# Four tokens' expert choice packed into one digit on TensorE, and the merged expert stage's first loads in another order

## The chip, the cores and the metric

The kernel runs on one core of one Trainium2 chip. The metric is the device time of one execution, in microseconds (us); the median of several runs counts. The engines are PE (TensorE), DVE (VectorE), ACT (ScalarE), POOL (GpSimd) and SP (SyncE). SP and ACT issue the plain loads and stores, POOL the indirect ones.

## What is computed

Two transformer layers over 8 sequences of 1024 tokens with 256 features. Each layer is attention, then a mixture-of-experts feed-forward part, each with a layer norm ahead of it, one behind it and a residual. What matters here is the first layer's expert part:

```
scores = sigmoid(x @ router.T)                     # 8192 tokens, 64 experts
top_idx = top_k(scores + bias, 6)                  # six experts for each token
each expert keeps the first CAP = 96 tokens that chose it, in token order
out = scatter-add over experts of weight * (gelu(x_e @ w1[e]) @ w2[e])
out = out + gelu(x @ sw1.T) @ sw2.T                # shared expert, all tokens
```

## The kernel before

The program is a row of stages with a barrier between them: qkv, softmax attention, projection with routing (`phase_project_route`, names `prj_...`), the merged stage with the shared expert and the 64 experts (`phase_shared_and_experts`, names `moe_...`), then the second layer's three stages. Within a stage each engine runs its own list of instructions, and semaphores join them. All matrix products with split operands use a high and a low part, three products for one.

**Projection stage.** 16 blocks of 512 tokens go through a software pipeline of four steps (a, b, c, d), a block one step further in each turn. Step a divides the attention sums (`att`, L976) and splits them (`ah`, `al`). Step b is the projection on PE (24 products into `y_ps`), its variance on DVE, the scaled copy `yn` on ACT. Step c adds the residual, takes its variance, normalizes (`xn`, L1071), turns it with PE and splits it (`xh`, `xl`). Step d computes the logits (24 products into `l_ps`), the sigmoid (`sc`, L1060), and on DVE the six highest (`choose`, ending in `mask`, 128 tokens x 4 x 64 experts of 0 and 1). PE then turns `mask` with four transposes into `r_ps` (64 experts x 512 tokens, L1142), ACT copies it to `rt` (L1095), and SP stores it into `chosen` (64 x 8192 floats in DRAM, 2 MB in all, L894). Behind it SP stores the normalized rows with their weights (L898).

**Merged stage.** DVE has to find, for each expert, the first 96 tokens that chose it. It loads `chosen` as 128 rows (two halves of the tokens for each of 64 experts, 4096 floats a row, two loads issued by ACT at L1435). `pack` makes one digit of four tokens (three strided operations, L1362 and L1364) and a key from digit and position (L1365, L1366). `largest` then takes the 96 largest keys in twelve rounds of MAX8 and MATCH_REPLACE8 over 1024 keys; the two halves are joined (SP moves one half to the other's partitions, `moved`), `unpack` gives token numbers, and a third `largest` leaves the list `first` (L1404). PE turns the list (L1506), DVE makes `slots` of it, and POOL can gather the experts' tokens.

Meanwhile PE works on the shared expert: 44 pieces (`ALONE`) ahead of the list, the rest between the experts. It starts when the first weights are split (`w_split`) and the first block of x (`xh`, `xl`) is loaded. ACT makes the high part of both shared weights (`w1h`, `w2h`, L1438), DVE the low part (`split`, L1381), POOL the low part of the hidden values of the first six blocks (`hl`, L1325). DVE's order is split of w1, wait for the choice, `pack`, split of w2, `largest`. SP issues in this order: w1f, x of block 0, w2f, x of block 1, then the weights of the first six experts (12 loads of 128 KB), and then what `follow` asks for.

```
split(0, w1h, w1l, w1f)
e.wait_ge(choice_loaded, 32)
e.wait_ge(iotas_ready, 2)
pack()
split(1, w2h, w2l, w2f)
largest(val[:], key[:])
```

Of the kernel before, what the change touches and what calls it, by code (L numbers as in the profile page):

```python
# [8 lines left out]
ALU = mybir.AluOpType  # L9
# [5 lines left out]
N = B * T  # L15
NH, HD = 16, 16
P = 128
KC = C // P
BLK = 512
# [7 lines left out]
E1, K1, F1, SF1 = 8, 4, 128, 512  # L27
XW = C + E0
EPS = 1e-5

# [680 lines left out]
def identity(e, step, ident):  # L711
    step(e.memset(ident[:], 0.0))  # L712
    step(e.affine_select(out=ident[:], in_=ident[:], compare_op=ALU.not_equal, fill=1.0, base=0,  # L713
                         pattern=[[-1, ident.shape[0]]], channel_multiplier=1))
# [39 lines left out]
def phase_project_route(nc, layer, o_d, rden_d, x_d, wp_d, rw_d, rb_d, yb_d, xo_d, xh_d, xl_d, xg_d, rt_d):  # L754
# [7 lines left out]
    with Phase(nc, f"prj{layer}") as ph:  # L762
# [29 lines left out]
        ssum = ph.sb("ssum", [P, TPB])  # L792
        rt = ph.sb("rt", [E, 2, BLK])
        t_ps = ph.ps("t_ps", [P, KC, BLK])
        y_ps = ph.ps("y_ps", [P, TPB, C])
        l_ps = ph.ps("l_ps", [P, TPB, E])
        r_ps = ph.ps("r_ps", [E, BLK])
        if layer == 1:
# [61 lines left out]
        with nc.Block() as block:  # L860
# [62 lines left out]
            def _(e):  # L923
                step = Chain(e, pool_chain)
                identity(e, step, ident)
                step(e.memset(mhalf[:], -0.5))
                e.sem_inc(pe_consts, 1)
# [177 lines left out]
            def _(e):  # L1105
# [11 lines left out]
                def stages(a, b, c, d):  # L1117
# [21 lines left out]
                    if d is not None:  # L1139
                        e.wait_ge(choice_ready, 1)  # L1140
                        for t in range(TPB):
                            i = e.transpose(r_ps[:, t * P:(t + 1) * P], mask[:, t], ident[:])  # L1142
                        i.then_inc(choice_turned, 1)
                        take(e, (choice_ready, 1))
# [7 lines left out]
def phase_shared_and_experts(nc, xh_d, xl_d, s1_d, s2_d, mt_d, sh_d, acc0_d, acc1_d, xg_d, w1_d, w2_d):  # L1152

    HALF = N // 2
    PACK = 4
    GROUPS = HALF // PACK
    WORD = 2 ** PACK
    ROUNDS = CAP // 8
# [24 lines left out]
    with Phase(nc, "moe") as ph:  # L1183
# [12 lines left out]
        zero = ph.sb("zero", [DUMMY, XW])  # L1196
        chosen = ph.sb("chosen", [P, HALF])
        bits = ph.sb("bits", [P, GROUPS])
# [64 lines left out]
        with nc.Block() as block:  # L1263
            @block.sync
            def _(e):
# [20 lines left out]
                e.dma_start(w1f[:], s1_d).then_inc(w_loaded[0], 16)  # L1286
                load(0)
                e.dma_start(w2f[:], s2_d).then_inc(w_loaded[1], 16)
                load(1)
                for n in range(SETS):  # L1290
                    load_experts(n)
# [60 lines left out]
            def _(e):  # L1352
# [7 lines left out]
                def pack():  # L1360
                    member = chosen[:].rearrange("p (g i) -> p g i", i=PACK)
                    step(e.scalar_tensor_tensor(bits[:], member[:, :, 0], 2.0, member[:, :, 1], ALU.mult, ALU.add))  # L1362
                    for i in range(2, PACK):
                        step(e.scalar_tensor_tensor(bits[:], bits[:], 2.0, member[:, :, i], ALU.mult, ALU.add))  # L1364
                    step(e.scalar_tensor_tensor(key[:], bits[:], 0.0, early[:], ALU.is_gt, ALU.mult))  # L1365
                    step(e.tensor_tensor(key[:], key[:], bits[:], ALU.add))  # L1366
# [16 lines left out]

                split(0, w1h, w1l, w1f)
                e.wait_ge(choice_loaded, 32)
                e.wait_ge(iotas_ready, 2)
                pack()
                split(1, w2h, w2l, w2f)
                largest(val[:], key[:])
# [43 lines left out]
            def _(e):  # L1433
                for i in range(2):
                    e.dma_start(chosen[i * E0:(i + 1) * E0], mt_d[:, i * HALF:(i + 1) * HALF]).then_inc(choice_loaded, 16)  # L1435
                for n, (high, full) in enumerate(((w1h, w1f), (w2h, w2f))):
# [1282 lines left out]
def build(nc, x, w_attn, w_proj, router0, bias0, w1, w2, sw1, sw2, w_qkv, bqk, bv, w_out, b_out, router1, bias1,  # L2719
          gate, up, down, s_gate, s_up, s_down, out):  # L2720

    def dram(name, *shape):
        return nc.dram_tensor(name, shape, fp32, kind="Internal").ap()
# [9 lines left out]
    rows = dram("expert_rows", N + DUMMY, XW)  # L2733
    chosen = dram("chosen", E0, N)
    shared = dram("shared", N, C)
# [66 lines left out]
```

## Time and profile before

| | |
|---|---|
| median of 3 runs | 3302.39 us (3301.63 to 3307.78) |
| the profiled execution's own time | 3321.07 us |
| its span, first to last instruction | 3319.4 us |
| mean granted TensorE clock | 0.908 |
| busy: PE, DVE, ACT, POOL | 2858.0, 2207.0, 1602.5, 730.4 us |
| projection stage | about 1122 to 1396.8 us of the span |
| merged stage | 1396.8 to about 1722 us |

The rows were read from one profiled execution; times are us from its first instruction. A product's duration includes the depth of the pipeline, so two in a row start closer together than they last. In a table by stretches, the granted clock 1.00 is the higher of the engine's two levels (2.4 GHz), 0.50 the lower (1.2 GHz).

### The profile page before, as it was taken

How to read it: one execution, taken by the hardware profiler on the slowest of the kernel's cores; microseconds unless marked ns; L12 is line 12 of the kernel's file. 1: busy time of each engine (PE TensorE's matmuls, PEld its weight loads, DVE VectorE, ACT ScalarE, POOL GpSimd, SP SyncE). 2: the span in 40 equal slices, each digit the busy share in tenths (PEclk: the TensorE clock that was granted, in tenths of full speed). 3: DMA queues.
4: the chain of work that ended last, by engine and by line, in shares of the span. 5: the costliest groups of instructions: out<-in, count | busy, mean ns of one | idle time of the engine just before them, and what ended most of it. 6: DMA issues, size and time to landing. Idle time of an engine off the chain costs nothing. (4 is left out here: it accounts for less than half of the span.)

```text
span 3319.4 us, 59131 instructions
## 1 busy us (share of the span) xinstructions
PE 2858.0 (86%) x19969; PEld 2057.9 (62%) x19969; DVE 2207.0 (66%) x6121; ACT 1602.5 (48%) x2398; POOL 730.4 (22%) x877
## 2 busy tenths in 40 slices
PE   7849999999999577578856777999399999999998
PEld 6734444444444266467755564556288888888887
DVE  5548999999999278593327773434466666666664
ACT  3313777777777444343315553445244444444443
POOL 0021222222222133236754431222000000000000
PEclk9877999999999766689988997889699999999999
DMA  7996656666664278647868986543343434333241
GB/s 199 254 200 90 115 112 105 111 113 112 114 112 84 89 251 288 213 159 205 220 163 249 299 267 221 172 152 114 126 110 81 96 96 89 102 82 109 74 98 45
DMA packets 429959, 489.03 MB, mean 147 GB/s; under 512 B 92880, under 2 KB 310000, under 8 KB 429552
## 3 DMA queue, kind: packets, MB, share of 16 engines
q1 hardware_dynamic: 419072, 470.52, 55.3%
q0 software_dynamic: 10240, 14.16, 2.4%
q10 hardware_dynamic: 496, 2.42, 0.3%
q8 instruction: 85, 1.39, 0.2%
q14 instruction: 66, 0.54, 0.1%
HBM read 280.34 MB, written 206.10 MB: 147 GB/s over the span
## 5 line engine op out<-in xcount | busy, mean ns | idle before, releaser
L545 ACT ACTIVATE att_pr<-att_e_ps 128x1024 f32<-128x1024 f32 (+2 forms) x640 | 567.2, 938 | 202.2 <-PE att_e_ps L597 202.2
L573 PE MATMUL att_m_ps<-att_ks,att_qs 63*128 63x512 f32 (+3 forms) x1536 | 465.7, 433 | 46.7 <-PEq L39 38.3
L507 DVE CUSTOM_DVE_ANT_0 att_kept<-att_m_ps,att_causal 128x256 f32<-128x256 f32 (+3 forms) x1024 | 448.5, 488 | 47.9 <-DVEq L39 21.9
L573 PEld LDWEIGHTS att_m_ps<-att_ks,att_qs 63*128 63x128 f32 x1536 | 234.1, 189 | 376.8 <-DVE att_mx L510 148.4
L510 DVE TENSOR_REDUCE att_mx<-att_m_ps 128x1 f32<-128x512 f32 x512 | 323.4, 684 | 21.4 <-PE att_m_ps L573 17.4
L486 POOL TENSOR_SCALAR_AFFINE_SELECT att_pr<-att_pr 128x256 f32<-128x256 f32 (+1 forms) x384 | 181.2, 484 | 695.8 <-PEq L588 692.2
L617 PE MATMUL att_o_ps<-att_pr,att_vs 128*32 128x512 f32 (+3 forms) x3072 | 328.9, 501 | 3.0 <-ACT att_pr L545 1.6
L2587 ACT ACTIVATE fin_hh<-fin_hid 128x512 fp32r<-128x512 f32 x192 | 121.4, 632 | 397.9 <-DVE fin_hid L2433 300.0
L597 PE MATMUL att_e_ps<-att_qs,att_ks 64*128 64x512 f32 (+3 forms) x1536 | 269.2, 376 | 5.8 <-ACT att_pr L545 3.2
L2326 POOL TENSOR_TENSOR fin_rs<-fin_ve,fin_mhalf 128x4 f32<-128x4 f32 x48 | 48.4, 1007 | 927.5 <-POOLq L39 927.5
L2429 DVE TENSOR_TENSOR fin_hid<-fin_gate,fin_u_ps 128x512 f32<-128x512 f32 x192 | 131.7, 686 | 136.4 <-ACT fin_gate L2581 82.6
L732 PE MATMUL fin_f_ps<-fin_fhd,fin_hh 128*128 128x256 f32 x768 | 219.5, 286 | 0.2 <-DVE fin_hl L2448 0.2
L732 PE MATMUL fin_f_ps<-fin_fhd,fin_hl 128*128 128x256 f32 x768 | 216.2, 282 | 0.0
L732 PE MATMUL fin_f_ps<-fin_fld,fin_hh 128*128 128x256 f32 x768 | 216.2, 282 | 0.0
L2448 DVE TENSOR_TENSOR fin_hl<-fin_hid,fin_hh 128x512 fp32r<-128x512 f32 x192 | 132.6, 691 | 104.6 <-ACT fin_hh L2587 100.8
L1932 DVE TENSOR_TENSOR lin_am<-lin_a_ps,lin_tri 128x512 f32<-128x512 f32 x128 | 88.5, 692 | 151.2 <-PE lin_a_ps L2015 151.2
L597 PEld LDWEIGHTS att_e_ps<-att_qs,att_ks 64*128 64x128 f32 x1536 | 150.2, 187 | 38.5 <-ACT att_pr L545 15.0
L732 PE MATMUL fin_u_ps<-fin_xh,fin_fhu 128*128 128x512 f32 x384 | 153.0, 398 | 0.0
L732 PE MATMUL fin_g_ps<-fin_xh,fin_fhg 128*128 128x512 f32 x384 | 152.4, 397 | 0.0
L732 PE MATMUL fin_g_ps<-fin_xh,fin_flg 128*128 128x512 f32 x384 | 151.9, 396 | 0.0
L732 PE MATMUL fin_u_ps<-fin_xh,fin_flu 128*128 128x512 f32 x384 | 151.6, 395 | 0.0
L732 PE MATMUL fin_u_ps<-fin_xl,fin_fhu 128*128 128x512 f32 x384 | 151.4, 394 | 0.0
(332 smaller groups left out, 6905.0 us busy)
## 6 DMA issues: line engine op xcount, KB each, us to landing
fin_raw<-weights SPq DMA_DIRECT2D x32, 1024.0 KB, 14.1
att_qs<-q_high SPq DMA_DIRECT2D x128, 128.0 KB, 5.0
att_ks<-k_high SPq DMA_DIRECT2D x128, 128.0 KB, 6.6
attended<-att_ot SPq DMA_DIRECT2D x64, 256.0 KB
acc<-att_zero SPq DMA_DIRECT2D x64, 256.0 KB, 2.2
moe_w<-w SPq DMA_DIRECT2D x128, 128.0 KB
lqk_a<-acc SPq DMA_DIRECT2D x32, 512.0 KB
attended<-lin_ot SPq DMA_DIRECT2D x32, 512.0 KB, 3.5
```

Of the source, the lines that this page charges most:

```text
L486: e.affine_select(out=blk, in_=blk, compare_op=ALU.is_ge, fill=0.0, base=0, pattern=lead + [[1, P]], channel_multiplier=-1).then_inc(maske ...
L507: e.tensor_tensor_reduce(kept[:, n % MBUF, 0:w], m_ps[:, n % MBUF, 0:w], causal[:, BLK - w:], 1.0, -3e38, ALU.add, ALU.max, mx[:, h, at, q ...
L510: e.reduce_max(mx[:, h, at, q:q + 1], m_ps[:, n % MBUF, 0:w], AX.X).then_inc(m_free, 1)
L545: e.activation(out, src, ACT.Exp).then_inc(exp_done, 1)
L573: e.matmul(m_ps[:, (2 * i + n) % MBUF, 0:w], qs[rows, j, p, q * P:(q + 1) * P], ks[rows, j, p, h * BLK:h * BLK + w], start=True, stop=True ...
L597: i = e.matmul(e_ps[:, s % 2, n, m * w:(m + 1) * w], ks[rows, j, p, k * P:(k + 1) * P], qs[rows, j, p, (h + 1) * BLK - w:(h + 1) * BLK], s ...
L617: i = e.matmul(o_ps[32 * hd:32 * hd + 32, BLK - w:BLK], vs[:, j, k, hd * VW:hd * VW + 32], pr[:, u % NPR, hd // 2, hd % 2, 0:w], start=k = ...
L732: i = e.matmul(out, a, b, start=first and n == 0, stop=last and n == len(terms) - 1, **kw)
L1932: e.tensor_tensor(am[:, n % 2, 0:F // 2].rearrange("p (r h) q -> p r h q", h=2), a_ps[:, 0:2, 0:2 * P].rearrange("p r (h q) -> p r h q", h=2),
L2429: product_ = e.tensor_tensor(hid[:, c % 2], gate[:, c % 2], u_ps[:, c % 2], ALU.mult)
L2448: e.tensor_tensor(hl[:, c % 3], hid[:, c % 2], hh[:, c % 3].bitcast(fp32), ALU.subtract).then_inc(hl_ready, 1)
L2587: e.activation(hh[:, c % 3], hid[:, c % 2], ACT.Copy).then_inc(hh_ready, 1)
```

## The change

The projection stage no longer turns the mask; PE multiplies it with a small matrix `digits` (128 tokens x 32 groups, with 8, 4, 2, 1 down each group of four tokens), so that `r_ps` holds one digit for four tokens of an expert. POOL builds `digits` at the start of the stage with a memset and four selects. `r_ps`, `rt`, the store and `chosen` in DRAM become a quarter of their size (0.5 MB in all). In the merged stage the two loads bring the digits straight into `bits` (1024 floats a row), and the three packing operations go away. DVE packs the key ahead of both weight splits. SP waits for the choice and for w1f before it issues w2f, and for block 0's x before it issues the experts' weights.

```diff
--- before.py
+++ after.py
@@ -26,6 +26,8 @@
 CAP = 2 * ((512 * K0 + E0 - 1) // E0)
 E1, K1, F1, SF1 = 8, 4, 128, 512
 XW = C + E0
+PACK = 4
+WORD = 2 ** PACK
 EPS = 1e-5
 
 
@@ -790,11 +792,12 @@
         pick = ph.sb("pick", [P, TPB, 8])
         mask = ph.sb("mask", [P, TPB, E])
         ssum = ph.sb("ssum", [P, TPB])
-        rt = ph.sb("rt", [E, 2, BLK])
+        rt = ph.sb("rt", [E, 2, BLK // PACK])
+        digits = ph.sb("digits", [P, P // PACK])
         t_ps = ph.ps("t_ps", [P, KC, BLK])
         y_ps = ph.ps("y_ps", [P, TPB, C])
         l_ps = ph.ps("l_ps", [P, TPB, E])
-        r_ps = ph.ps("r_ps", [E, BLK])
+        r_ps = ph.ps("r_ps", [E, BLK // PACK])
         if layer == 1:
             ybias = ph.sb("ybias", [P, C])
             y = ph.sb("y", [P, TPB, C])
@@ -923,6 +926,11 @@
             def _(e):
                 step = Chain(e, pool_chain)
                 identity(e, step, ident)
+                step(e.memset(digits[:], 0.0))
+                for n in range(PACK):
+                    step(e.affine_select(out=digits[:], in_=digits[:], compare_op=ALU.not_equal,
+                                         fill=float(2 ** (PACK - 1 - n)), base=-n, pattern=[[-PACK, P // PACK]],
+                                         channel_multiplier=1))
                 step(e.memset(mhalf[:], -0.5))
                 e.sem_inc(pe_consts, 1)
                 step.close()
@@ -1139,7 +1147,8 @@
                     if d is not None:
                         e.wait_ge(choice_ready, 1)
                         for t in range(TPB):
-                            i = e.transpose(r_ps[:, t * P:(t + 1) * P], mask[:, t], ident[:])
+                            cols = slice(t * (P // PACK), (t + 1) * (P // PACK))
+                            i = e.matmul(r_ps[:, cols], mask[:, t], digits[:], start=True, stop=True)
                         i.then_inc(choice_turned, 1)
                         take(e, (choice_ready, 1))
 
@@ -1152,9 +1161,7 @@
 def phase_shared_and_experts(nc, xh_d, xl_d, s1_d, s2_d, mt_d, sh_d, acc0_d, acc1_d, xg_d, w1_d, w2_d):
 
     HALF = N // 2
-    PACK = 4
     GROUPS = HALF // PACK
-    WORD = 2 ** PACK
     ROUNDS = CAP // 8
     NF = SF0 // P
     NB = 2 * B
@@ -1194,7 +1201,6 @@
         hl = ph.sb("hl", [P, 2, NF, BLK], f32r)
         out = ph.sb("out", [P, 2, TPB, C])
         zero = ph.sb("zero", [DUMMY, XW])
-        chosen = ph.sb("chosen", [P, HALF])
         bits = ph.sb("bits", [P, GROUPS])
         early = ph.sb("early", [P, GROUPS])
         key = ph.sb("key", [P, GROUPS])
@@ -1285,8 +1291,11 @@
 
                 e.dma_start(w1f[:], s1_d).then_inc(w_loaded[0], 16)
                 load(0)
+                e.wait_ge(choice_loaded, 32)
+                e.wait_ge(w_loaded[0], 16)
                 e.dma_start(w2f[:], s2_d).then_inc(w_loaded[1], 16)
                 load(1)
+                e.wait_ge(loaded[0], 32)
                 for n in range(SETS):
                     load_experts(n)
                 for k in range(MOVE):
@@ -1358,10 +1367,6 @@
                         step(e.match_replace(src, dst[:, 8 * r:8 * r + 8], src, -1.0))
 
                 def pack():
-                    member = chosen[:].rearrange("p (g i) -> p g i", i=PACK)
-                    step(e.scalar_tensor_tensor(bits[:], member[:, :, 0], 2.0, member[:, :, 1], ALU.mult, ALU.add))
-                    for i in range(2, PACK):
-                        step(e.scalar_tensor_tensor(bits[:], bits[:], 2.0, member[:, :, i], ALU.mult, ALU.add))
                     step(e.scalar_tensor_tensor(key[:], bits[:], 0.0, early[:], ALU.is_gt, ALU.mult))
                     step(e.tensor_tensor(key[:], key[:], bits[:], ALU.add))
 
@@ -1381,10 +1386,10 @@
                     step(e.tensor_tensor(low[:], full[:], high[:].bitcast(fp32), ALU.subtract))
                     e.sem_inc(w_split, 1)
 
-                split(0, w1h, w1l, w1f)
                 e.wait_ge(choice_loaded, 32)
                 e.wait_ge(iotas_ready, 2)
                 pack()
+                split(0, w1h, w1l, w1f)
                 split(1, w2h, w2l, w2f)
                 largest(val[:], key[:])
                 step(e.tensor_scalar(val[:], val[:], 0.0, None, ALU.max))
@@ -1432,7 +1437,7 @@
             @block.scalar
             def _(e):
                 for i in range(2):
-                    e.dma_start(chosen[i * E0:(i + 1) * E0], mt_d[:, i * HALF:(i + 1) * HALF]).then_inc(choice_loaded, 16)
+                    e.dma_start(bits[i * E0:(i + 1) * E0], mt_d[:, i * GROUPS:(i + 1) * GROUPS]).then_inc(choice_loaded, 16)
                 for n, (high, full) in enumerate(((w1h, w1f), (w2h, w2f))):
                     e.wait_ge(w_loaded[n], 16)
                     e.activation(high[:], full[:], ACT.Copy).then_inc(w_high, 1)
@@ -2731,7 +2736,7 @@
     x1 = dram("x1", N, C)
     x1h, x1l = dram("x1_high", *features), dram("x1_low", *features)
     rows = dram("expert_rows", N + DUMMY, XW)
-    chosen = dram("chosen", E0, N)
+    chosen = dram("chosen", E0, N // PACK)
     shared = dram("shared", N, C)
     acc0, acc1 = dram("acc0", N + DUMMY, C), dram("acc1", N + DUMMY, C)
     x2 = dram("x2", N, C)
```

## Rows read from the trace of the kernel before

**Rows 1.** Waits from 1392 to 1500 us: engine, line, awaited; us, times, longest.
```profile
PE moe_h_ps L732 <- DMA moe_xl<-x_low: 23.3, 1, 23.3
...
PE moe_t_ps L1506 <- DVE moe_first L1404: 13.9, 1, 13.9
ACT moe_w2h L1438 <- DMA moe_w2f<-sw: 12.8, 1, 12.8
...
DVE moe_bits L1362 <- DMA moe_chosen<-chosen: 8.4, 1, 8.4
...
DVE moe_first L1357 <- DMA moe_both<-moe_val: 1.3, 1, 1.3
```

**Rows 2.** Timeline around the stages' border: start, us, engine, line, operation, [idle before].
```profile
1391.71 0.47 SPq L894 DMA_DIRECT2D chosen<-prj_rt  x1
...
1396.90 1.20 ACTq L1435 DMA_DIRECT2D moe_chosen<-chosen  x2
...
1401.72 1.06 ACT L1438 ACTIVATE moe_w1h<-moe_w1f 128x1024 fp32r<-128x1024 f32 x1 [10.04 <-DMA moe_w1f<-sw]
...
1412.47 1.97 DVE L1362 SCALAR_TENSOR_TENSOR moe_bits<-moe_chosen 128x1024 f32<-128x1024 f32 x1 [8.43 <-DMA moe_chosen<-chosen]
...
1414.39 0.77 PE L732 MATMUL moe_h_ps<-moe_xh,moe_w1h 128*128 128x512 f32 x1 [23.33 <-DMA moe_xl<-x_low]
1414.47 4.11 DVE L1364 SCALAR_TENSOR_TENSOR moe_bits<-moe_bits,moe_chosen 128x1024 f32<-128x1024 f32 x2
...
1418.61 1.23 DVE L1365 SCALAR_TENSOR_TENSOR moe_key<-moe_bits,moe_early 128x1024 f32<-128x1024 f32 x1
...
1419.87 2.20 DVE L1366 TENSOR_TENSOR moe_key<-moe_key,moe_bits 128x1024 f32<-128x1024 f32 x1
...
1422.11 2.20 DVE L1381 TENSOR_TENSOR moe_w2l<-moe_w2f,moe_w2h 128x1024 fp32r<-128x1024 f32 x1
```

**Rows 3.** DVE's timeline in the merged stage, from the first round to the list.
```profile
1424.44 1.23 DVE L1357 MAX8 moe_val<-moe_key 128x8 f32<-128x1024 f32 x1
...
1455.46 0.21 DVE L1390 TENSOR_SCALAR moe_val<-moe_val 128x96 f32<-128x96 f32 x1
...
1470.32 1.16 DVE L1377 SCALAR_TENSOR_TENSOR moe_left<-moe_bit,moe_left 64x96 f32<-64x96 f32 x1
...
1492.24 0.25 DVE L1404 TENSOR_TENSOR moe_first<-moe_first,moe_left 64x96 f32<-64x96 f32 x1
```

**Rows 4.** Three stretches: us, busy (x) PE, PEld, DVE, ACT, POOL, clock, DMA share, GB/s.
```profile
1398.00:1401.70 3.70, 0.00 (x0) 0.00 (x0) 0.00 (x0) 0.00 (x0) 1.11 (x4) 0.50 1.02 259
1401.70:1412.40 10.70, 0.00 (x0) 0.00 (x0) 1.23 (x1) 1.06 (x1) 0.00 (x0) 0.50 0.99 215
1412.40:1416.00 3.60, 1.61 (x4) 1.35 (x5) 3.50 (x2) 0.44 (x1) 0.00 (x0) 0.50 1.04 394
```

**Rows 5.** POOL's timeline in the merged stage: three of its five bursts.
```profile
1419.40 12.35 POOL L1325 TENSOR_TENSOR moe_hl<-moe_hg,moe_hh 128x512 fp32r<-128x512 f32 x8 [19.81 <-ACT moe_hg L1450]
...
1447.61 5.38 POOL L1325 TENSOR_TENSOR moe_hl<-moe_hg,moe_hh 128x512 fp32r<-128x512 f32 x4 [5.84 <-ACT moe_hg L1450]
...
1470.05 5.37 POOL L1325 TENSOR_TENSOR moe_hl<-moe_hg,moe_hh 128x512 fp32r<-128x512 f32 x4 [5.85 <-ACT moe_hg L1450]
```

**Rows 6.** The tile `r_ps` of the projection stage: PE's instructions, min/median/max ns.
```profile
L1142 PE MATMUL prj_r_ps<-prj_ident,prj_mask x64: 420/421/425, 1190.8 to 1390.6; 128*64 128x128 f32 x64
```

**Rows 7.** Waits of the projection stage, 1200 to 1380 us (13 turns).
```profile
PEld prj_y_ps L732 <- DVE prj_al L1036: 10.3, 12, 0.9
...
ACT prj_xn L1071 <- DVE prj_nmr L750: 2.2, 7, 0.4
```

**Rows 8.** PE alone in one projection turn, two stretches: us, busy (x), clock, DMA, GB/s.
```profile
1206.20:1211.50 5.30, 5.27 (x24) 0.50 0.61 200
1211.50:1214.30 2.80, 2.77 (x26) 1.00 0.98 262
```

**Rows 9.** POOL's last step of the projection stage's setup.
```profile
1125.33 0.10 POOL L926 MEMSET prj_mhalf<- 128x4 f32 x1
```

**Rows 10.** PE's first product of the projection stage.
```profile
1154.30 0.58 PE L732 MATMUL prj_y_ps<-prj_wh,prj_ah 128*128 128x256 f32 x1 [33.46 <-DVE prj_al L1036]
```

## The prediction

> **What bounds the kernel now.** I read the granted clock and the page first, then a table by stages, then the waits of the two stages that the diff touches, and at last their timelines. TensorE is the busiest engine over the span, but what counts is what ends last inside each stage. In the merged stage the waits show it: PE stands still for 13.9 us ahead of the turn of the list (L1506), and it waits there for DVE's last operation on the list, L1404 [rows 1]. So PE had finished its 44 pieces at 1492.5 - 13.9 = 1478.6, and DVE's chain from the choice to the list, which ends at 1492.5, sets when the experts begin [rows 3]. What comes behind it (gathers, 32 pairs, the second layer) hangs on that moment and moves with it.
>
> That chain starts late. DVE's first packing operation waits for the load of the choice until 1412.47, though the load was issued at 1396.90 [rows 1, 2]. PE's first product also waits, for block 0's x, until 1414.39 [rows 2]. While the choice was arriving the DMA engines were full at only 215 GB/s; as soon as it was in, they moved 394 [rows 4].
>
> In the projection stage PE waits in 12 of 13 turns for `al` ahead of the projection, after the transposes of the mask are through [rows 7]; four transposes of 0.42 us are not what ends last there [rows 6].
>
> **The change part by part.** First the loads. The choice shrinks from 2 MB to 0.5 MB. Before its end only w1f (0.5 MB) must flow beside it. In the first stretch 259 GB/s flowed, and w1f was in when ACT copied it at 1401.72 [rows 2, 4]. That is 1.05 MB (of 10^6 bytes), flowing from about 1398: 1398 + 1.05/0.259 = 1402.1 for both; at 215 GB/s it would be 1402.9, at 394 1400.7, but not ahead of w1f's 1401.7. I take 1402.1, since this stretch has the same two streams. So the choice comes 10.4 us earlier.
>
> Then SP. It now stands at a wait until 1402.1, and behind it are queued w2f, block 1's x, the experts' twelve loads and `follow`. Who waits for these? w2f: ACT's `w2h`, then DVE's split, then `largest`. Ahead of it in SP's queue is what is left of block 0's x (1.05 MB). With the choice in, only such loads are left, so I use the 394 of the third stretch: x at 1404.8, w2f at 1406.1; with 0.3 us for its completion (my allowance) 1406.4 [rows 4]. At 215 all the way w2f comes at 1398 + 2.62/0.215 = 1410.2, at 394 all the way at 1404.7. Block 1's x follows by 1409, and PE wants it after 24 products of block 0, 5 us or more behind its start at 1406 (24 products of half the columns took 5.27 us at the lower clock [rows 8]). The experts' weights are wanted only behind the list. Both cost nothing; without that cover each microsecond would be PE's.
>
> The Trainium skill, DMA: Bandwidth & Descriptors, "Where 436 GB/s comes from", has about 358 GB/s as the limit for loads from HBM. By it x and w2f after 1402.1 would take 4.4 us, w2f would come at 1406.8, and the forecast would be 0.4 us longer. The third stretch shows 394 here, above that figure, so the trace decides.
>
> Now DVE's chain, from 1402.1. The packing, 1412.47 to 1418.61, goes: 6.1 us [rows 2]. The key takes 1.23 + 0.03, the second key operation 2.20 beside POOL's work; without it I take 1.23, as L1365 with the same shape did [rows 2]. POOL's first burst begins 5 us behind PE's first product [rows 2, 5], so at 1411 it is too late to hold this up. Then the split of w1, moved behind the key, 1.23 likewise: done at 1402.1 + 3 x 1.26 = 1405.9. The split of w2 needs w2f at 1406.4 and ACT's copy of 1.06 [rows 2]: from 1407.5 to 1408.7, and the first MAX8 starts 0.13 us behind it as before (2.20 behind 1422.11, then 1424.44), at 1408.9 instead of 1424.44 [rows 2, 3]. Shift: 15.5 us.
>
> From there the rounds run as before, but other operations meet POOL's bursts. MAX8 takes its 1.23 us beside POOL too, as at 1424.44 inside the first burst; small operations with tensors do not: L1377 took 1.16 us at 1470.32, inside a burst, where L1404 with the same shape took 0.25 outside [rows 3, 5]. A burst is four operations in 5.37 us, 1.34 each, and one DVE operation got through with each: from 1470.32 to the burst's end at 1475.42 four, which would take 0.28 each, so 4.0 us were lost. PE's start moves from 1414.39 to 1406.0 (below), so the bursts move by 8.4: from 1447.61 to 1439.2, and the next (halfway between the two rows, 1458.8) to 1450.4. L1390 moves by 15.5 to 1439.9, into the first of these: three operations lose about 3.0, less the 1.3 us wait for the moved half, which they cover: +1.7 [rows 1, 3, 5]. The second `largest` ends ten operations of 0.25 ahead of L1377, at about 1467.7; it would now end at 1453.9, 1.9 us ahead of the second burst's end, where one or two operations go through instead of seven: +1.5. Net 3.2 - 4.0 = -0.8. The bounds are -4.0 (nothing meets) and +3.0 (a whole burst more). The list is ready at 1492.5 - 16.3 = 1476.2.
>
> PE: its first product needs w1 split (1405.9) and x (1404.8): 1406.0, which is 8.4 earlier. At the same speed its 44 pieces end at 1478.6 - 8.4 = 1470.2, still 6 us ahead of the list. So DVE's chain stays last, PE's wait shrinks from 13.9 to about 6, and the whole 16.3 counts.
>
> The projection stage. Four matmuls of 32 columns take the place of four transposes of 128; I know no row of a 32-column product. Its bounds are nothing and the old 0.42 us; either is hidden, since PE waits for `al` behind it [rows 6, 7]. Without that cover it would be at most 0.42 x 4 x 16 = 27 us of PE, all of it there before too. ACT's copy shrinks but stands last in ACT's turn: nothing. Building `digits` is five operations of at most 0.35 each on POOL, 1.8 us behind 1125.4; PE's first product comes at 1154.3: hidden [rows 9, 10]. At the stage's end the last store of `rt` is issued at 1391.71, for 0.47 us, and the store of the rows stands behind it [rows 2]; a smaller `r_ps` and copy bring that forward by 0 to 0.5 us. I take 0.3.
>
> Sum: 16.3 + 0.3 = 16.6 us. Against the profiled execution 3321.07 - 16.6 = 3304.5; it ran 18.7 above the median, a difference that I carry over: 3302.4 - 16.6 = **3285.8 us**.
>
> **The rivals.** *Late w2f.* SP's new wait takes the place of the old one: w2f is issued only behind the choice and flows at 215 GB/s. It lands at 1410.2, the copy ends at 1411.3, the split now meets POOL (2.20), MAX8 starts at 1413.7: shift 10.7, total about 3291, with the bursts up to 3295. For it speaks the 215; against it, that this rate ended with the big choice [rows 4].
>
> *The choice is no faster.* If its 128 rows, not their bytes, set the 15 us, it lands at 1412.4, and SP's wait delays w2f to about 1416. Only the packing is saved: MAX8 at 1418.4, 6.0 us, 3296. Against it: w1f, with as many rows of its own, landed in 4.8 us beside it [rows 2].
>
> *The clock comes later (slower).* In each projection turn PE runs the 24 projection products at the lower clock and rises at their end; the 24 logit products then take 2.77 us at the higher level [rows 8]. If less PE work in `r_ps` delayed the rise past the logits, these would take twice that, and ACT's sigmoid and `xn` hang on them: 2.8 us x 13 turns = 36 us, 3322. It decides from 16.6/13 = 1.3 us a turn, a rise 2.6 us later. Against it: PE's work that goes is below 1.1 us a turn, and it ran ahead of a wait.
>
> *The clock comes earlier.* If the products in place of the transposes brought the rise forward by their own 1.1 us, half of that is saved a turn, where ACT does not wait for DVE's `nmr` anyway (it did in 7 of 13 [rows 7]): 0.5 x 6 to 13 = 3 to 6 us more, 3280 to 3283. The Trainium skill, TensorE: Matmul & The Clock Gate, "Part 4: PE-mode transpose", says that transposes do not count as busy for the clock the way products do; by that rule the change would go this way.
>
> **How the numbers follow.** Forecast (3281 to 3290, by w2f's and the bursts' bounds): 0.72. Late w2f, 3290 to 3295: 0.12. Earlier clock: 0.05. Choice no faster: 0.05. Later clock: 0.06. All bounds at their best give 1407.1 for MAX8 (key and w1 split behind w1f's 1401.7, w2 split behind), 17.3 + 4.0 + 0.5 = 21.8, or 3280.6. So the range is 3280 to 3295, with 0.11 outside it. A measurement of this kernel can tell about 0.2%, 6.6 us, from no change: faster 0.89, same 0.05 (choice no faster), slower 0.06.
>
> **What would show it.** In the profile of the changed kernel: the key operation starts near 1402 on the old time scale; MAX8 starts 15 us earlier; PE's wait ahead of L1506 shrinks to 4 to 9 us; the stretch after the list is as long as before; the projection turns keep their length. I am wrong if w2f lands past 1409, if PE's 44 pieces end after the list, or if the clock in the logits' stretch is not 1.00.

## The result, and the profile after

The changed kernel takes 3298.28 us in the median of 20 runs (3282.58 to 3309.12); the kernel before, run beside it, 3314.19 in the median of 20 (3301.63 to 3325.43). The ratio is 0.9953, 95% interval 0.9939 to 0.9966: of 3314.19 that is 15.6 us less (11.3 to 20.2). The change is faster, by about the 16.6 that were forecast. The time itself lies above the range of 3280 to 3295, because the kernel before is slower than its first three runs: of its 20, which include those three, only two took less than 3306.76.

By stages the difference looks otherwise than its sum. In this table "to list" runs from the start of the merged stage to PE's turn of the list, "pairs" from there to the stage's end, and "last" is the projection and FFN of the second layer. All are us between the first instructions of the stages, one profiled execution a column; the first column is the kernel whose rows stand above. The right half holds later runs of the two kernels, told below.

| stage | before | after | before_2 | before_3 | after_2 | after_3 | after_4 |
|---|---|---|---|---|---|---|---|
| QKV | 226.2 | 225.9 | 229.1 | 229.7 | 227.2 | 229.1 | 229.7 |
| softmax attention | 898.4 | 895.2 | 896.9 | 897.2 | 898.7 | 899.5 | 897.9 |
| projection | 272.3 | 272.3 | 274.6 | 271.5 | 272.8 | 272.4 | 273.5 |
| to list | 95.6 | 82.3 | 95.1 | 94.6 | 82.4 | 82.1 | 82.7 |
| pairs | 230.1 | 224.0 | 232.8 | 228.6 | 228.2 | 228.2 | 227.0 |
| linear QKV | 292.0 | 292.0 | 293.8 | 291.3 | 294.0 | 294.4 | 296.0 |
| linear attention | 320.3 | 308.3 | 317.5 | 314.2 | 317.4 | 321.8 | 308.4 |
| last | 984.5 | 989.9 | 984.8 | 984.6 | 988.7 | 988.6 | 989.3 |
| span | 3319.4 | 3289.9 | 3324.6 | 3311.7 | 3309.4 | 3316.1 | 3304.5 |

Two rows differ by kernel in every execution: the way to the list (95.1 to 82.4 in the mean, -12.7) and the last stage (984.6 to 989.1, +4.5), whose code the change does not touch. The pairs are 3.7 shorter in the mean (224 to 228 against 229 to 233), within the spread of what follows. Linear attention takes 314 to 320 us with the kernel before and 308 to 322 with the changed one.

Here is the border of the stages in the changed kernel, timeline (start, us, engine, line, operation, [idle before]), which answers to [rows 2] and the first line of [rows 3]:

```profile
1393.44 0.35 SPq L1292 DMA_DIRECT2D moe_w1f<-sw  x1
...
1393.45 1.19 ACTq L1440 DMA_DIRECT2D moe_bits<-chosen  x2
1393.84 0.43 SPq L1274 DMA_DIRECT2D moe_xh<-x_high  x1
...
1394.32 0.47 SPq L1275 DMA_DIRECT2D moe_xl<-x_low  x1
...
1397.69 1.06 ACT L1443 ACTIVATE moe_w1h<-moe_w1f 128x1024 fp32r<-128x1024 f32 x1 [9.31 <-DMA moe_w1f<-sw]
1401.49 0.34 SPq L1296 DMA_DIRECT2D moe_w2f<-sw  x1
1401.50 1.23 DVE L1370 SCALAR_TENSOR_TENSOR moe_key<-moe_bits,moe_early 128x1024 f32<-128x1024 f32 x1 [12.54 <-DMA moe_bits<-chosen]
...
1402.76 1.22 DVE L1371 TENSOR_TENSOR moe_key<-moe_key,moe_bits 128x1024 f32<-128x1024 f32 x1
...
1404.02 1.22 DVE L1386 TENSOR_TENSOR moe_w1l<-moe_w1f,moe_w1h 128x1024 fp32r<-128x1024 f32 x1
...
1405.30 1.06 ACT L1443 ACTIVATE moe_w2h<-moe_w2f 128x1024 fp32r<-128x1024 f32 x1 [6.56 <-DMA moe_w2f<-sw]
...
1406.39 1.23 DVE L1386 TENSOR_TENSOR moe_w2l<-moe_w2f,moe_w2h 128x1024 fp32r<-128x1024 f32 x1 [1.15 <-ACT moe_w2h L1443]
...
1407.77 1.23 DVE L1366 MAX8 moe_val<-moe_key 128x8 f32<-128x1024 f32 x1 [0.15 <-DVE moe_w2l L1386]
```

The chain reads as it was drawn: choice, two key operations, two splits of 1.22 to 1.23 each, 1.15 us of waiting for `w2h`, MAX8. Counted from the stage's first DMA issue, the choice is used at 8.05 us (before: 15.57), the first MAX8 starts at 14.33 (27.54). Between `w1f` and SP's wait stand the two loads of block 0's x (1393.84, 1394.32): 1.05 MB more beside the choice. Three stretches of the changed kernel, with the columns of [rows 4], show how long they flowed:

```profile
1394.40:1398.00 3.60, 0.00 (x0) 0.00 (x0) 0.00 (x0) 0.31 (x1) 1.28 (x4) 0.50 0.96 259
1398.00:1401.50 3.50, 0.00 (x0) 0.00 (x0) 0.00 (x0) 0.74 (x1) 0.00 (x0) 0.50 1.04 297
1401.50:1405.30 3.80, 0.00 (x0) 0.00 (x0) 3.67 (x3) 0.00 (x0) 0.00 (x0) 0.50 0.75 247
```

The first two moved 3.6 x 259 + 3.5 x 297 = 1970 KB by the time of the choice: nearly all of w1f, the choice and x (2.1 MB) together, not w1f and the choice alone. Behind the choice, while w2f was on its way, 247 flowed at a DMA share of 0.75: x was nearly in, and w2f was only issued at 1401.49.

The waits of the changed kernel from 1388 to 1490 us (us, times, longest) answer to [rows 1]:

```profile
PE moe_h_ps L734 <- DVEq L1387: 17.3, 1, 17.3
DVE moe_key L1370 <- DMA moe_bits<-chosen: 12.5, 1, 12.5
...
PE moe_t_ps L1511 <- DVE moe_first L1409: 5.8, 1, 5.8
...
DVE moe_w2l L1386 <- ACT moe_w2h L1443: 1.1, 1, 1.1
```

PE's wait ahead of the list shrank from 13.9 to 5.8 us, and DVE's list is still what ends last. The first line is new: PE's first product now waits for DVE's split of w1, which stands behind the choice, and starts 11.96 us into the stage (before 17.51, when it waited for x). Behind the first round, DVE's small operations again meet POOL's bursts (timeline of DVE, then of POOL, in the changed kernel; compare [rows 3, 5]):

```profile
1439.14 1.06 DVE L1397 TENSOR_SCALAR moe_first<-moe_val 64x96 f32<-64x96 f32 x1 [0.16 <-DVE moe_val L1395]
1440.23 1.36 DVE L1398 TENSOR_TENSOR moe_both<-moe_val,moe_first 64x96 f32<-64x96 f32 x1
...
1451.63 1.13 DVE L1401 TENSOR_SCALAR moe_first<-moe_first 64x96 f32<-64x96 f32 x1
1452.79 1.32 DVE L1374 TENSOR_SCALAR moe_group<-moe_first 64x96 f32<-64x96 f32 x1
```

```profile
1438.82 5.37 POOL L1334 TENSOR_TENSOR moe_hl<-moe_hg,moe_hh 128x512 fp32r<-128x512 f32 x4 [5.85 <-ACT moe_hg L1455]
1450.04 5.37 POOL L1334 TENSOR_TENSOR moe_hl<-moe_hg,moe_hh 128x512 fp32r<-128x512 f32 x4 [5.85 <-ACT moe_hg L1455]
```

Each of the four falls into a burst and takes 1.06 to 1.36 us. This fits the Trainium skill, SBUF — State Buffer, "SBUF: two separate sides": GpSimd and those DVE operations that run in a two-port mode or have two inputs in SBUF share one pair of ports, which the first to come holds for its whole instruction while the other waits. Three of the four have one input (L1397, L1401, L1374); which mode they ran in the trace does not tell. Between the first MAX8 and the list, four small operations are slowed like this before (5.1 us, and 1.3 us of waiting for the moved half) and five in the changed kernel (6.2 us, and no wait).

### The profile page after: what moved, and what is told of

It reads as the page before. It is cut to its first block and busy times, and to the rows that moved or that the text cites. A ratio compares the mean times of both kernels' runs of the same rounds, so it can differ in the third digit from the quotient of the medians.

```text
span 3289.9 us, 59266 instructions
## 1 busy us (share of the span) xinstructions
PE 2849.7 (87%) x20033; PEld 2063.0 (63%) x20033; DVE 2197.0 (67%) x6118; ACT 1596.2 (49%) x2398; POOL 729.6 (22%) x882
## 5 line engine op out<-in xcount | busy, mean ns | idle before, releaser
L599 PEld LDWEIGHTS att_e_ps<-att_qs,att_ks 64*128 64x128 f32 x1536 | 150.2, 187 | 36.2 <-ACT att_pr L547 13.9
```

Source lines behind the costliest of these rows:

```text
L599: i = e.matmul(e_ps[:, s % 2, n, m * w:(m + 1) * w], ks[rows, j, p, k * P:(k + 1) * P], qs[rows, j, p, (h + 1) * BLK - w:(h + 1) * BLK], s ...
```

## The experiments

**The two kernels again.** The profiled execution after was 29.5 us shorter than that of before, more than the list explains, so both were profiled twice more on one chip.

> The unchanged kernel once more, to see what a second execution of the same program does to each stage. Theory A (the 12 us that the base was off, and the 10 us by which stages without a change differed between the first two profiles, lie in executions, not in the change): stages without a change differ from the first profile by several us (attention, linear attention and the last stage at least), the merged stage's start-to-list stretch stays at 95.6 within 1, the list-to-end stretch differs from 230.1 by some us too. Theory B (the list-to-end stretch is really shorter in the changed kernel, 224.3 against 230.1): this stretch stays at 230 within 1.

> The changed kernel once more. Start-to-list of the merged stage: 82.1 within 1 by both theories, if the list is a fixed chain. Theory A: list-to-end anywhere between 222 and 232, as in the kernel before. Theory B: list-to-end stays near 224. Projection stage 272 within 1 if the clock does the same in each turn.

> A third profile of the unchanged kernel, for the spread of each stage. Start-to-list 95.6 within 1 (both theories). Theory A: its list-to-end lies within the spread of the changed kernel's; theory B: 230 within 1.

> A third profile of the changed kernel. Start-to-list 82.1 within 1. Theory A: the means of list-to-end over three profiles of each kernel differ by less than 3 us; theory B: by 5 to 6.

Measured: 3326.32 and 3313.44 before, 3311.13 and 3317.84 after. The table above holds their stages. The list is about 12.7 us earlier each time; what made the first profile of the changed kernel so short was linear attention (308.3, then 317.4 and 321.8), which no edit touches. That part is the spread of executions. For the pairs neither theory holds as it stands: the means of three profiles differ by 3.6, and the kernel before does not stay at 230 within 1 (228.6 and 232.8). The last stage is a third thing that neither theory had: 4.5 us longer each time.

**Does block 0's x delay the choice?** Its loads go behind the waits:

```diff
 e.dma_start(w1f[:], s1_d).then_inc(w_loaded[0], 16)
-load(0)
 e.wait_ge(choice_loaded, 32)
 e.wait_ge(w_loaded[0], 16)
+load(0)
 e.dma_start(w2f[:], s2_d).then_inc(w_loaded[1], 16)
```

> Edit: the changed kernel, with block 0's x issued behind the two waits instead of ahead of them, so that only w1f flows beside the choice. Times are from the start of the merged stage; in the changed kernel the choice is used at 8.05 us, the first MAX8 begins at 14.3 and PE turns the list at 82.3. Theory A (the choice comes as late as it does because x's 1.05 MB share the DMA engines with it): 1.05 MB at about 260 GB/s, so the choice is used at 4.8 to 5.8; x and w2f come behind it, 1.57 MB at about 300 GB/s, so w2f is no earlier than now, and the first MAX8 stays at 14 to 15.5, the list at 82 to 83.5. Theory B (a fixed cost of the choice's own 128 rows or of its issue sets it): the choice stays at 7.5 to 8.2, w2f is later by about 3, MAX8 at 16 to 17.5, the list at 84 to 85.5. Last stage, which neither edit nor change touches: 988.6 to 990 as in the changed kernel if it hangs on the smaller tensor for the choice in memory or on PE's instructions.

Measured (timeline; the stage starts at 1396.90):

```profile
1403.27 1.22 DVE L1370 SCALAR_TENSOR_TENSOR moe_key<-moe_bits,moe_early 128x1024 f32<-128x1024 f32 x1 [10.85 <-DMA moe_bits<-chosen]
...
1411.83 1.23 DVE L1386 TENSOR_TENSOR moe_w2l<-moe_w2f,moe_w2h 128x1024 fp32r<-128x1024 f32 x1 [4.83 <-ACT moe_w2h L1443]
...
1413.21 1.23 DVE L1366 MAX8 moe_val<-moe_key 128x8 f32<-128x1024 f32 x1 [0.15 <-DVE moe_w2l L1386]
```

The choice is used at 6.37 us, between the two theories: sharing with x costs 1.7 of the 2.9 us by which the forecast (5.2) missed 8.05; the other 1.2 us stay when x is out of the way. And the gain is given back at once: `w2f` now comes behind x, DVE waits 4.83 us for it, MAX8 starts at 16.31, 2 us later than in the changed kernel. The list came at 82.3 all the same, since from MAX8 to the list this kernel took 66.0 us instead of 67.8: the bursts start within 0.5 us of where they did, the rounds 2 us later, and three small operations are slowed (3.7 us) instead of five (6.2). Total 3303.12.

**The digits alone, the order alone.** First the changed kernel without SP's waits and with the split of w1 ahead of the choice:

```diff
-e.wait_ge(choice_loaded, 32)
-e.wait_ge(w_loaded[0], 16)
 e.dma_start(w2f[:], s2_d).then_inc(w_loaded[1], 16)
 load(1)
-e.wait_ge(loaded[0], 32)
...
+split(0, w1h, w1l, w1f)
 e.wait_ge(choice_loaded, 32)
...
-split(0, w1h, w1l, w1f)
```

> Edit: the changed kernel with SP's three waits taken out and the split of w1 back ahead of the choice, so the digits alone. Times from the start of the merged stage. Theory A (SP's waits keep other loads off the choice, as the forecast had it): without them the choice is used later than 8.05, at 9 to 11, and the list comes at 82 to 84. Theory B (the waits do nothing for the choice, since x is ahead of them anyway, and they only delay w2f): the choice stays at 7.5 to 8.5, the w1 split is done ahead of it, w2f is there sooner, MAX8 begins at 11 to 12.5 and the list comes at 79 to 80.5, so the waits and the order of DVE's work cost about 2.3 us. Last stage: 988 to 990 if the smaller tensor for the choice, or what PE and POOL do in the projection, goes with its length; 984.6 if SP's waits do.

Measured (timeline; start at 1399.07):

```profile
1407.29 1.23 DVE L1367 SCALAR_TENSOR_TENSOR moe_key<-moe_bits,moe_early 128x1024 f32<-128x1024 f32 x1 [1.76 <-DMA moe_bits<-chosen]
...
1411.00 1.23 DVE L1383 TENSOR_TENSOR moe_w2l<-moe_w2f,moe_w2h 128x1024 fp32r<-128x1024 f32 x1 [1.23 <-ACT moe_w2h L1440]
...
1412.36 1.23 DVE L1363 MAX8 moe_val<-moe_key 128x8 f32<-128x1024 f32 x1
```

The choice is used at 8.22 us, as with the waits (8.02 to 8.78 in four profiles): the loads issued behind x do it no harm. MAX8 starts at 13.29 (1.0 earlier, and a little later than theory B had it) and the list comes at 79.5, 2.8 us earlier than with the waits. Total 3297.71. So the change's new order costs about 2.8 us against the digits alone. About 1.0 of it lies ahead of MAX8, where ACT can copy w2f 1.1 us earlier (10.77 against 11.86). About 1.6 lies behind it (66.2 us instead of 67.8): with w1 split ahead of the choice PE starts at 9.59 instead of 11.96, POOL's bursts come 3.1 us earlier, and they slow three small operations instead of five. SP's waits and the place of w1's split were changed together, so what each is worth alone is not shown.

Now the kernel before with SP's three waits and the key ahead of the splits, the choice still 2 MB:

```diff
 load(0)
+e.wait_ge(choice_loaded, 32)
+e.wait_ge(w_loaded[0], 16)
 e.dma_start(w2f[:], s2_d).then_inc(w_loaded[1], 16)
 load(1)
+e.wait_ge(loaded[0], 32)
...
-split(0, w1h, w1l, w1f)
 e.wait_ge(choice_loaded, 32)
 e.wait_ge(iotas_ready, 2)
 pack()
+split(0, w1h, w1l, w1f)
```

> Edit: the kernel before with SP's three waits and the key ahead of the split of w1, the choice still 2 MB of one value a token, packed by DVE. Times from the start of the merged stage; before: choice 15.6, MAX8 27.6, list 95.1. Theory A (the gain is all in the digits): 3.7 MB must be in before the choice is used, at 215 to 260 GB/s, so it is used at 14 to 16.5, the packing and the two splits follow, MAX8 at 26 to 29 and the list at 93.5 to 96.5. Theory B (a good part of the gain is SP's order): the choice is used at 11 to 12 and the list comes at 89 to 91. Last stage: 984.6 as before if its length goes with the smaller tensor or with the projection's instructions, 988.6 or more if it goes with SP's waits.

Measured (timeline; start at 1402.88):

```profile
1417.40 1.97 DVE L1365 SCALAR_TENSOR_TENSOR moe_bits<-moe_chosen 128x1024 f32<-128x1024 f32 x1 [19.46 <-DMA moe_chosen<-chosen]
...
1427.35 1.22 DVE L1384 TENSOR_TENSOR moe_w2l<-moe_w2f,moe_w2h 128x1024 fp32r<-128x1024 f32 x1
```

The choice is used at 14.52 and the list comes at 93.7: theory A. With the large choice the order is worth 1.4 us against the mean of before, whose profiles lie between 94.6 and 95.7; with the small one it is a loss; the gain is that of the digits. The last stage took 985.7. Total 3298.57, in which a short linear attention (303.4) and short pairs (221.4) hide that the list hardly moved.

**The choice first.** The changed kernel with the choice at the head of SP's queue, no waits on SP, and the two subtractions on POOL:

```diff
 # SP
+for i in range(2):
+    e.dma_start(bits[i * E0:(i + 1) * E0], mt_d[:, i * GROUPS:(i + 1) * GROUPS]).then_inc(choice_loaded, 16)
 e.dma_start(w1f[:], s1_d).then_inc(w_loaded[0], 16)
...
 # POOL, ahead of its bursts
+for n, (high, low, full) in enumerate(((w1h, w1l, w1f), (w2h, w2l, w2f))):
+    e.wait_ge(w_high, n + 1)
+    e.tensor_tensor(low[:], full[:], high[:].bitcast(fp32), ALU.subtract).then_inc(w_split, 1)
```

> Edit: the changed kernel with the choice issued first on SP's queue, SP's three waits taken out, and the low halves of w1 and w2 (a subtraction each) computed on POOL instead of DVE. Times from the start of the merged stage. Theory A (the bytes ahead of the choice on the DMA engines set when it comes, and DVE's chain sets the list): the choice is used at 3.5 to 5.5, DVE needs only the two key operations, MAX8 begins at 6.5 to 8.5 and the list is ready at 74 to 76.5. PE, whose first product comes at about 12 and whose 44 pieces take 64, then ends last: it turns the list at 75.5 to 78, and its wait for the list is below 1 us. Theory B (the choice comes at a fixed 8 us): MAX8 at 10.5, the list at 78 to 79. Last stage 988 to 990 if it goes with the smaller tensor or the projection's instructions.

Measured (timeline; start at 1401.70), PE's turn of the list last:

```profile
1406.34 1.23 DVE L1373 SCALAR_TENSOR_TENSOR moe_key<-moe_bits,moe_early 128x1024 f32<-128x1024 f32 x1 [9.25 <-DMA moe_bits<-chosen]
...
1408.86 1.23 DVE L1369 MAX8 moe_val<-moe_key 128x8 f32<-128x1024 f32 x1
...
1476.22 0.26 PE L1505 MATMUL moe_t_ps<-moe_ident,moe_first 64*96 64x64 f32 x1
```

The choice is used at 4.64, MAX8 starts at 7.16, and PE turns the list at 74.5 without a wait in front of it: PE's 44 pieces end last in this profile. Theory A. Total 3296.27. In a second profile of this kernel (first_pool_timed, below) the list came at 75.6, and DVE ended last again, as its waits show:

```profile
PE moe_t_ps L1505 <- DVE moe_first L1405: 2.1, 1, 2.1
```

There PE started 1.1 us earlier (10.19 instead of 11.27), POOL's bursts with it, and they slowed four of DVE's small operations (5.3 us) instead of one (1.3). PE and DVE's list are now within some 2 us of each other, and which ends last changes from run to run.

**Why is the last stage longer?** In its loop the stretch that grows is one turn of rows on PE. Timeline of the same turn, PE, and DVE's statistics ahead of it: first before_2, then after_2.

```profile
2763.99 0.38 DVE L742 BATCH_NORM_AGGREGATE fin_mv<-fin_st 128x2 f32<-128x6 f32 x4
...
2780.27 1.04 PE L2639 MATMUL fin_w_ps<-fin_ident,fin_row 128*128 128x128 f32 x8
```

```profile
2746.61 0.18 DVE L744 BATCH_NORM_AGGREGATE fin_mv<-fin_st 128x2 f32<-128x6 f32 x1
2747.00 0.31 DVE L744 BATCH_NORM_AGGREGATE fin_mv<-fin_st 128x2 f32<-128x6 f32 x3 [0.21 <-issue]
...
2762.65 1.56 PE L2644 MATMUL fin_w_ps<-fin_ident,fin_row 128*128 128x128 f32 x8
```

In the changed kernel DVE stops among four equal operations, waiting for nothing that the profile names ("issue"). The group takes 0.33 us longer (from its start to the next operation 0.83 instead of 0.50), what DVE and ACT make of it comes that much later against PE, and PE's turn of the rows stretches from 1.04 to 1.56 us. Held against before_2, after_2 falls back by about 0.6 us in each of the five passes of the loop from 328 us of the stage on, 3.1 of its 3.9. The change took three operations out of DVE's program (2080 instructions, then 2077), so everything behind stands three places further forward. To test that, three writes of zeros, which nothing reads, go in where DVE waits for the choice anyway:

```diff
+for _ in range(3):
+    step(e.memset(val[:], 0.0))
 e.wait_ge(choice_loaded, 32)
```

> Edit: the changed kernel with three writes of zeros to the small tile val put on DVE ahead of its wait for the choice, where DVE stands idle for 12 us; nothing reads them. DVE's program then has as many instructions as that of the kernel before (2080; the change had taken it to 2077), and the last stage's loop stands at the same place in it. Theory A (the last stage is 4.4 us longer in the changed kernel because DVE stops inside its loop, 'issue' at the group fin_mv, at a place that shifts with the number of instructions ahead): the stop at fin_mv is gone and the last stage takes 984.5 to 985.9, the list still comes 82 to 82.6 after the stage's start, and the kernel is about 4 us faster than the changed kernel beside it. Theory B (the smaller tensor for the choice in memory, or the projection's other instructions on PE and POOL, make the stage longer): it stays at 988.5 to 990, and the time is that of the changed kernel.

Measured: the last stage takes 985.1, and the same place reads (timeline):

```profile
2738.43 0.38 DVE L744 BATCH_NORM_AGGREGATE fin_mv<-fin_st 128x2 f32<-128x6 f32 x4
...
2754.88 1.04 PE L2646 MATMUL fin_w_ps<-fin_ident,fin_row 128*128 128x128 f32 x8
```

The stop is gone. List at 82.4, the total 3303.45 us in the median of 12 runs, ratio 0.9957 (0.9942 to 0.9973). Theory B falls: the smaller tensor and the projection's instructions are still there. All kernels with 2080 instructions on DVE have 983.7 to 985.7 in the last stage, those with 2077 988.6 to 989.9, those with 2072 987.3 and 987.5. These last are the kernel with the choice first, whose DVE program has five instructions fewer than the changed kernel's. In it the group `fin_mv` has no stop, and one stands five instructions further on in the loop (timeline of first_pool, second pass):

```profile
2618.80 0.38 DVE L744 BATCH_NORM_AGGREGATE fin_mv<-fin_st 128x2 f32<-128x6 f32 x4
2619.30 0.17 DVE L746 TENSOR_SCALAR fin_ve<-fin_mv 128x4 f32<-128x4 f32 x1
2619.88 0.69 DVE L2428 TENSOR_TENSOR fin_hid<-fin_gate,fin_u_ps 128x512 f32<-128x512 f32 x1 [0.41 <-issue]
```

Counted in DVE's program, both stops stand at the same place, behind instruction 1546: in the changed kernel that is the first of the four `fin_mv`, here `fin_ve` (two waits, which the timeline does not list, stand between it and `fin_hid`). So the stop keeps its distance from the program's start, and the loop slides past it. With 2080 instructions two of DVE's statistics operations (`fin_st`) meet at that place and follow each other without a stop; why they do is not shown.

What makes DVE stop there no view names. The Trainium skill, Runtime: NRT & Kernel Launch, "Instruction fetch mechanics", says that an engine's code comes in blocks of 256 instructions and that a branch to one not at hand stalls the engine; a stop that hangs on the place in the program agrees with that. The same section of the Trainium skill calls the crossing of a block mostly hidden; if the stop is such a crossing, it is hidden with 2080 instructions and costs the stage 4.5 us with 2077. A fetch under way at the stop is not seen: of instruction packets the trace of after_2 has none from 2742 to 2753 us, around the stop at 2746.8. The cause behind the place stays open.

**All together, and the changed kernel beside it.** The same for the kernel with the choice first (eight writes, 2072 to 2080), that kernel itself, and the changed kernel, all in the same rounds.

> Edit: the kernel with the choice first on SP's queue and the splits on POOL, with eight writes of zeros to val on DVE ahead of its wait for the choice, which bring DVE's program from 2072 instructions to 2080. The writes take less than 1 us and end ahead of the choice. Theory A (place of DVE's loop code): the last stage goes from 987.3 to 984.5 to 985.9, the list comes at 74.3 to 75, the kernel is some 8 us faster than the one the change made from the list and 4 more from the last stage: 10 to 13 us in all, 25 to 32 below the kernel before. Theory B: the last stage stays near 987.3.

> The kernel with the choice first on SP's queue and the splits on POOL, now timed in rounds. From its list at 74.5 against 82.3 in the changed kernel and a last stage at 987.3 against 988.9 it should be 9 us faster than the changed kernel and 22 to 28 us faster than the kernel before, if the stages between cost what they cost there; if PE's later first product or POOL's splits cost something behind the list, 4 to 8 us faster than the changed kernel.

> The changed kernel itself, unedited, timed on the same chip and in the same rounds as the other three, so that they have something to be held against. Expected by the stages seen so far: list 12.8 us earlier, last stage 4.4 us longer, the 32 pairs 0 to 4 us shorter, so 8 to 13 us below the kernel before; by the interval of the first timing 11 to 20.

| kernel | median, us | ratio to before | interval | to list | last |
|---|---|---|---|---|---|
| before (25 runs) | 3318.76 | | | | |
| changed (after_4, 12) | 3308.25 | 0.9973 | 0.9956 to 0.9990 | 82.7 | 989.3 |
| changed, padded (12) | 3303.45 | 0.9957 | 0.9942 to 0.9973 | 82.4 | 985.1 |
| choice first (8) | 3296.95 | 0.9941 | 0.9919 to 0.9964 | 75.6 | 987.5 |
| choice first, padded (6) | 3286.95 | 0.9916 | 0.9892 to 0.9940 | 75.6 | 983.7 |

The padded kernel with the choice first is the best: 3318.76 x 0.0084 = 27.9 us less than before (19.9 to 35.8). Its list came 0.6 us later than expected (DVE ended last, PE waited 2.1 us) and its last stage 0.8 shorter. Against the changed kernel beside it 10 to 13 us were expected, and the medians are 21.3 apart; list (7.1) and last stage (5.6) give 12.7 of that. The choice first without padding stands 19.6 us below before (11.9 to 26.9), where 22 to 28 were expected. The order of the four kernels is the one that list and last stage give, but the steps between their medians (4.8 for the padding, 11.3 for the choice first, 10.0 for the padding there) are known no better than the intervals; the stages carry the conclusion. The second timing of the changed kernel, 9.0 us less than before (3.3 to 14.6), lies lower than the first (11.3 to 20.2); the stages' -12.7 and +4.5, with the pairs' -3.7, make -11.9, which both allow.

## Why the prediction was right and wrong

**The base, wrong.** "It ran 18.7 above the median, a difference that I carry over": the step took three runs (3301.63 to 3307.78) for the kernel's typical time and the profiled 3321.07 for an outlier. The three were the more unusual ones: their median lies 11.8 below that of the 20 runs, the profiled execution 6.9 above it. Of 25 further runs of the kernel before, in the last rounds, none was below 3307.63, the median was 3318.76, and linear attention alone spreads over 14 us in the profiles. This step alone put the time outside the range: 16.6 less than 3314.19 would have been 3297.6, and 3298.28 was measured.

**The choice, mis-sized.** "Before its end only w1f (0.5 MB) must flow beside it": the diff leaves block 0's x ahead of SP's wait. The choice came 7.5 us earlier instead of 10.4. x costs 1.7 of the missing 2.9; the rest was there without x, and its cause is open. The rate behind the choice was wrong too, 247 GB/s where the sum had 394. But x, which the sum let flow there, was nearly in, so that w2's copy began 3.8 us behind the choice, where 4.3 were added up for w2f's landing.

**DVE's chain from the choice to MAX8, right.** Packing gone, key and splits at 1.22 to 1.23, w2's wait 1.15: 6.27 us from the choice to MAX8, where 6.8 were worked out. With the late choice in front, MAX8 came 13.2 us earlier instead of 15.5. That lies nearly midway between the forecast and *Late w2f* (10.7), but not by that rival's path: ACT copied `w2f` 3.8 us behind its issue, where the rival had about 8 us. What the sum did not weigh is the old order with the digits: without SP's waits, and with w1's split ahead of the choice, the list comes 2.8 us earlier.

**POOL's bursts.** The shift of -0.8 came out at -0.2 (68.05 to 67.8 us from MAX8 to the list). The mechanism was right: small operations meet two bursts, in this profile two in the first and three in the second, where three and one or two were forecast. The times 1438.82 and 1450.04 look like the 1439.2 and 1450.4 of the text, but those are on the old scale, and the changed kernel's merged stage begins 3.4 us earlier: counted from the stage's start the bursts came at 45.4 and 56.6 us instead of 42.3 and 53.5. DVE's operations were late by nearly as much, so they met all the same; that is luck. What the overlap costs differs from kernel to kernel: 66.0 us from MAX8 to the list with x behind the waits, 67.8 in the changed kernel.

**PE, right about what ends last, not about when.** It ends 5.8 us ahead of the list (forecast about 6), so the whole shift of the list counts. But its first product came 11.96 us into the stage instead of 9.1, since w1's split stands behind the choice: PE and the list were late together, and their distance came out by that.

**The projection stage, right within its spread.** 272.8 us before and 272.8 after in the means; the 0.3 us can't be seen, and neither rival about the clock shows: they would have moved it by 3 us or more. The products of 32 columns, for which there was no row, look like this in the changed kernel:

```profile
L1151 PE MATMUL prj_r_ps<-prj_digits,prj_mask x128: 293/294/317, 1185.8 to 1387.8; 128*64 128x32 f32 x128
```

They are 128 where the transposes were 64, two for each product, and from the first one's start to the last one's end a turn's four products take 1.06 us, as the four transposes did. The 24 logit products take 2.8 us in the first 14 of the 16 turns with either kernel.

**The list in all** came 12.7 us earlier in the means, not 16.3; in the two first profiles 13.4, of which 7.5 are the choice, 5.7 the way from there to MAX8 and 0.2 the rest.

**The last stage, not foreseen.** "The stretch after the list is as long as before" fails by +4.5 us through three instructions fewer on DVE. So the 15.6 us of the first timing agree with the forecast 16.6 partly by chance: two terms that were missed, the list's 3.6 and the last stage's 4.5, lie against the pairs' -3.7 and the spread. That the pairs are shorter because of the change is not shown: they took 221 to 233 us over all kernels, 221.4 with the order alone.

## What to carry to other kernels

A load that has to come first is put first in a queue; a wait that stood behind block 0's x kept nothing off the choice here (used at 8.2 us without it), and together with DVE's new order it cost 2.8 us. Compare profiles stage by stage, with several executions of each kernel, before a total is believed: a base from three runs was 12 to 16 us off, as much as the whole gain. When instructions go from one engine's program, look at the later loops of that engine too.

## What the runs showed of the hardware

Three instructions fewer on DVE in the merged stage brought a stop of about 0.3 us into the loop of the last stage and made that stage 4.5 us longer; three writes of zeros took it away, and with five instructions fewer again it stood five instructions further on. Small DVE operations of 0.20 to 0.25 us took 1.06 to 1.45 us inside POOL's bursts, and as one to five of them met a burst, DVE's way from the first MAX8 to the list took 65 to 68 us. Four products of 32 columns took PE 1.06 us, as long as four transposes of 128. An unchanged stage, linear attention, took 303 to 322 us from one execution to the next.
